# Constant rows of keys and queries written into the transposed stacks instead of being multiplied in

## The chip, the cores and the metric

The kernel runs on the 8 cores of one Trainium2 chip (two dies of four cores). Every core runs the same program on its own share of the output. The metric is the device time of the slowest core in microseconds (us). Five engines of a core matter here: TensorE (PE, with its weight loads shown as PEld), VectorE (DVE), ScalarE (ACT), GpSimd (POOL), and SyncE (SP), which issues the transfers.

## The reference

Two layers on a sequence of 2048 tokens of width 256. The first layer is a Mamba-2 mixer (`_L0_attn_ref`) and a mix of eight 256x256 factors, both on the normalised input. The second layer is causal attention with 16 query heads on 4 key heads, head width 16, beside a mixture of 16 experts with a shared one. What is computed around the change is this:

```python
    x = x + _L0_attn_ref(xn, ...) + _L0_ffn_ref(xn, ...)
    xn = _layernorm(x, axis=-1)
    ...
        q = _apply_rope(q, sin, cos, half)
        k = _apply_rope(k, sin, cos, half)
        qg = q.reshape(b, t, HKV, GROUP, DH)
        att = jnp.einsum('bthgd,bshd->bhgts', qg, k) / np.float32(np.sqrt(DH))
        att = jnp.where(causal[None, None, None, :, :], att, -jnp.inf)
        att = jax.nn.softmax(att, axis=-1)
```

## The kernel before, in words

Every core runs the whole mixer over all 2048 tokens and then the second layer for its own 256 tokens. `mixer_phase` is the first part (0 to 307 us of the span), `own_phase` the second (from 307.8 us on). Between them all engines meet at a barrier.

Keys and queries are stored with their head width across partitions, in `kT` and `qT`. A float32 product is made of reduced-precision parts, so a key of 16 numbers is laid out as 64 rows: four pieces, high and low parts repeated, in a stack (`kst` for keys, `qst` for queries) with tokens on partitions and 64 columns per head. PE transposes a stack tile of 128 tokens into 64 rows of a PSUM bank. Two more rows, 64 and 65, carry a constant: 1 for the keys, 0 for the queries. The queries' two rows are later overwritten by ACT (`shift_rows`) with the negative row maximum in two parts, so that the score product subtracts the maximum by itself.

A "fill" makes one PSUM bank of 66 rows by 512 tokens: `key_fill` or `query_fill` issues four transposes of 128 tokens (L124 for keys, L137 for queries), then `fixed_rows` issues four bf16 products (L116) whose weights are a tile `fixed` of two columns and whose moving operand is the identity. ACT or DVE then copies the 66 rows of the bank to `kT` or `qT`.

There are 24 fills, 12 for each half of the tokens:

- The first half lies at the end of `mixer_phase` (285.9 to 303.7 us), in steps c = 15 to 17 of its loop. The bank of every small step comes from a ring of two banks (`RING`, `bank_of`). The table `BESIDE` puts pairs of fills beside the other steps of the ring: `tr2` (second normalisation transposed, L1179 and L1180), `kv` (key and value projection, L1198) and others. Before PE begins slot n of the ring it waits until ACT or DVE (`BY_DVE`) has emptied slot n - 2. The fills of a pair go to ACT (`ka`, `qa`) and DVE (`kd`, `qd`) in turn.
- The second half lies in `own_phase` (320.5 to 338.7 us), in the list `LATE`. The loop over slots n runs on PE in the order `scores(n)` (L1642), one or two `maximum(u)` (L1620, with a mask product L1623), the values product of an earlier slot (L1659), and for n = 2 to 7 two fills. DVE reduces each maximum chunk (L1892) and so empties one of two banks. ACT makes the exponentials (L1782). From n = 8 on the experts' products (L102 to L104) join, and the first of them waits until all late fills are copied out.

The stacks are written by ACT and DVE (`key_stack`, `query_high`, `query_low`); in `mixer_phase` they lie inside the free tiles `conv` and `pre`.

Of the kernel before, what the change touches and what calls it, by code (L numbers as in the profile page):

```python
# [83 lines left out]
SROWS = PARTS * DH  # L84
OW = P // GQ
# [33 lines left out]

def key_fill(nc, s, kst, bank, m):  # L120

    g, n = divmod(m, KEYS // BANK)
    for j in range(BANK // P):
        nc.tensor.transpose(bank[0:SROWS, j * P:(j + 1) * P], kst[:, n * BANK // P + j, g].rearrange("p r n -> p (r n)"), s.ident[:])  # L124
    return fixed_rows(nc, s, bank, 0)


def key_place(kT, bank, m):

    g, n = divmod(m, KEYS // BANK)  # L130
    return kT[0:SROWS + 2, g, n * BANK:(n + 1) * BANK], bank[0:SROWS + 2, :]


def query_fill(nc, s, qst, bank, g):

    for j in range(GQ):
        nc.tensor.transpose(bank[0:SROWS, j * P:(j + 1) * P], qst[:, g * GQ + j, :], s.ident[:])  # L137
    return fixed_rows(nc, s, bank, 1)


def query_place(qT, bank, g):
    to = qT[0:SROWS + 2, g, :].rearrange("p (s h q) -> p h s q", h=GQ, q=SQ)
    return to, bank[0:SROWS + 2, :].rearrange("p (h s q) -> p h s q", h=GQ, q=SQ)

# [139 lines left out]
def mixer_phase(nc, a, s):  # L284

    ctx = ExitStack()
    with ctx:
# [43 lines left out]
        kst = conv[:].rearrange("p k l -> p (k l)")[:, 0:KEYS // P * HKV * SROWS].rearrange("p (t g r n) -> p t g r n", g=HKV, r=2, n=2 * DH)  # L331

        spare = pre[:].rearrange("p k l -> p (k l)")
        qst = spare[:, 0:H * SROWS].rearrange("p (h n) -> p h n", h=H)
        q_rot = spare[:, H * SROWS:H * (SROWS + DH)].rearrange("p (h d) -> p h d", h=H)
        q_parts = [spare[:, H * (SROWS + DH) + n * QW // 2:H * (SROWS + DH) + (n + 1) * QW // 2].rearrange("p (h d) -> p h d", h=H) for n in range(4)]
# [106 lines left out]
        def _(pool):  # L443
# [32 lines left out]
            nc.gpsimd.memset(s.fixed[:, 0, :], 1.0)  # L476
            nc.gpsimd.memset(s.fixed[:, 1, :], 0.0)
# [299 lines left out]
        def _(dve):  # L777
# [254 lines left out]
            for c in range(LAST_STEP):  # L1032
# [432 lines left out]
def own_phase(nc, a, s, out):  # L1465

    ctx = ExitStack()
    with ctx:
        def sb(name, shape, dt=F32):
            return ctx.enter_context(nc.sbuf_tensor(name, shape, dt))  # L1470
# [10 lines left out]
        qst, kst = sb("qst", [P, H, SROWS]), sb("kst", [P, KEYS // P, HKV, 2, 2 * DH])  # L1481
# [63 lines left out]
        def _(pool):  # L1545
# [3 lines left out]
            key_sums(nc, s, key_step)  # L1549
            pool.wait_ge(key_step, 4)  # L1550
# [30 lines left out]
        def _(pe):  # L1581
# [27 lines left out]
            def maximum(u):  # L1609
# [5 lines left out]
                if u == LAST_CHUNK[NPART // OT - 1] + 1:  # L1615
# [4 lines left out]
                i = nc.tensor.matmul(psum[:, bank, 0:w], qT[h][0:SROWS + 2, g, sp % SPH * P:(sp % SPH + 1) * P],  # L1620
                                     kT[first // KEYS][0:SROWS + 2, g, first % KEYS:first % KEYS + w], start=True, stop=not last)
# [4 lines left out]
            def shifts(p):  # L1626

                pe.wait_ge(shift_ready, p + 1)
                wait(pe, fin_out, misc_before("shift", p, "finish"))
                for n in range(SPH):  # L1630
                    i = nc.tensor.matmul(psum[SROWS:SROWS + 2, B_MISC, n * P:(n + 1) * P], shift[:, p % 2, n, :], ident[:], start=True, stop=True)  # L1631
                i.then_inc(shift_mm, 1)

            def scores(n):
# [4 lines left out]
                for j, at_col, w in unit:  # L1639
                    dst = psum[:, B_S + n % 2, at_col:at_col + w]  # L1640
                    diagonal = j // 2 >= h * SPH
                    i = nc.tensor.matmul(dst, kT[j * P // KEYS][0:SROWS + 2, g, j * P % KEYS:j * P % KEYS + P], qT[h][0:SROWS + 2, g, HALF - w:HALF],  # L1642
# [106 lines left out]
        def _(act):  # L1749
# [22 lines left out]
            def shift_rows(p):  # L1772
                g, h = PARTS_OF[p]
                act.wait_ge(shift_mm, p + 1)
                nc.scalar.activation(qT[h][SROWS:SROWS + 2, g, :], psum[SROWS:SROWS + 2, B_MISC, :], ACT.Copy).then_inc(shift_out, 1)
# [205 lines left out]
def program(nc, a, out):  # L1981
    with ExitStack() as ctx:
        def sb(name, shape, dt=F32):
            return ctx.enter_context(nc.sbuf_tensor(name, shape, dt))
# [21 lines left out]
        s.fixed = sb("fixed", [P, 2, 2], BF16)  # L2006
# [95 lines left out]
```

## Time and profile before

| | |
|---|---|
| Median of 3 timed runs | 478.01 us (477.67 to 520.13) |
| Profiled execution, its own time | 475.27 us |
| Its span, slowest core (core 7) | 473.5 us |
| Spans of the 8 cores | 470.2 to 473.5 us |
| PE busy | 444.9 us (94%) |
| DVE, ACT, POOL busy | 325.9, 224.6, 201.9 us |
| Mean granted TensorE clock, core 7 | 0.982 of full speed |

All stretches and rows in this document are of core 7 unless another is named. A row of the timeline gives the start in us from the span's start, the duration of the merged instructions, the engine, the line of the kernel, the operation, what it writes and reads, how many instructions are merged, and in square brackets how long the engine was idle before it and what ended that wait. "issue" means that the profile shows nothing that the engine waited for. For a merged group of n products the starts are spread over the duration, and one product alone is as long as its group in the list by source line says.

### The profile page before, as it was taken

The page shows a single profiled execution, that of the slowest core. Times are in us where ns is not written, and L with a number is a line of the kernel's source. Part 1 is how long each engine was busy: PE and PEld are TensorE (multiplying, and loading weights), DVE is VectorE, ACT ScalarE, POOL GpSimd, SP SyncE. Part 2 cuts the span into 40 slices and gives each one's busy share as a digit, 9 for nine tenths or more (in the row PEclk, how much of TensorE's full clock was granted, in tenths as well). Part 3 has the DMA queues.
Part 4 walks back from the last instruction along what each step waited for, and adds up shares of the span by engine and source line. Part 5 has one row for each costly group of instructions (what it writes and reads, how often), then busy time and mean ns, then how long its engine had stood idle before and what let it go on. Part 6 is the DMA issues. An engine that isn't in the chain of part 4 may idle for free. (4 is left out here: it accounts for less than half of the span.)

```text
span 473.5 us, 8950 instructions; the slowest of 8 cores (470.2 to 473.5 us)
## 1 busy us (share of the span) xinstructions
PE 444.9 (94%) x3216; PEld 322.5 (68%) x3216; DVE 325.9 (69%) x673; ACT 224.6 (47%) x474; POOL 201.9 (43%) x238
## 2 busy tenths in 40 slices
PE   5899899789999899997999989999999999999996
PEld 2755677567777677775777777665677767676774
DVE  3696878996779977879586753368666666666433
ACT  2257344256345482451753332335455555555553
POOL 6230424654334635373375653133234454444420
PEclk9799999999999999998999999989999999999998
DMA  8910000000000000000000000042112222222000
GB/s 213 287 62 14 1 1 1 1 2 0 1 0 2 1 1 1 0 2 0 1 1 2 0 2 0 1 123 67 36 36 68 68 68 69 69 68 71 31 2 24
DMA packets 7789, 16.54 MB, mean 35 GB/s; under 512 B 1217, under 2 KB 4162, under 8 KB 7618
## 3 DMA queue, kind: packets, MB, share of 16 engines
q1 hardware_dynamic: 7600, 15.93, 11.2%
q8 instruction: 27, 0.44, 0.4%
q14 instruction: 16, 0.13, 0.1%
q10 hardware_dynamic: 146, 0.03, 0.1%
HBM read 15.70 MB, written 0.26 MB: 34 GB/s over the span
## 5 line engine op out<-in xcount | busy, mean ns | idle before, releaser
L1892 DVE TENSOR_REDUCE part_max<-psum 128x1 f32<-128x512 f32 (+1 forms) x80 | 49.2, 633 | 30.1 <-PE psum L1620 22.9
L1782 ACT ACTIVATE probs<-psum 128x512 f32<-128x512 f32 (+1 forms) x80 | 44.3, 554 | 47.6 <-PE psum L1645 27.4
L517 POOL TENSOR_TENSOR zs<-yv,zs 128x512 f32<-128x512 f32 x16 | 21.8, 1364 | 97.7 <-DVE yv L929 95.0
L1555 POOL TENSOR_TENSOR ex_lo<-ex_raw,ex_hi 128x768 fp32r<-128x768 f32 x22 | 40.9, 1860 | 47.1 <-ACT ex_hi L1754 47.1
L829 DVE SCALAR_TENSOR_TENSOR conv<-pre,small,conv 128x512 f32<-128x512 f32 x60 | 51.0, 906 | 0.2
L507 POOL TENSOR_TENSOR scan<-scan,decay 128x512 f32<-128x512 f32 x16 | 26.5, 1658 | 32.1 <-DVE scan L910 32.0
L102 PE MATMUL psum<-stage 128*128 128x512 f32 (+1 forms) x80 | 34.7, 434 | 3.4 <-DVE stage L805 3.1
L682 ACT ACTIVATE yT<-psum 128x512 f32<-128x512 f32 x16 | 9.5, 596 | 55.6 <-PE psum L1264 55.6
L1659 PE MATMUL psum<-probs,values 128*32 128x128 f32 (+3 forms) x768 | 35.0, 256 | 0.0
L1572 POOL TENSOR_TENSOR h_lo<-gated,h_hi 128x256 fp32r<-128x256 f32 x22 | 16.2, 735 | 38.2 <-ACT h_hi L1830 38.2
L103 PE MATMUL psum<-stage 128*128 128x512 f32 (+1 forms) x80 | 31.9, 399 | 0.0
L677 ACT ACTIVATE scan<-psum 128x512 f32<-128x512 f32 x32 | 19.2, 599 | 26.7 <-PE psum L1223 26.6
L104 PE MATMUL psum<-stage 128*128 128x512 f32 (+1 forms) x80 | 31.7, 396 | 0.0
L1272 PE MATMUL psum<-wo,yT 128*128 128x256 f32 x128 | 30.5, 381 | 0.0
L1254 PE MATMUL psum<-scan 128*128 128x64 f32 x256 | 30.3, 272 | 0.0
L1254 PEld LDWEIGHTS psum<-scan 128*128 128x128 f32 x256 | 29.9, 192 | 0.0
L102 PE MATMUL psum<-xo_hi,ex_hi 128*128 128x256 f32 x88 | 29.1, 331 | 0.0
L1659 PEld LDWEIGHTS psum<-probs,values 128*32 128x32 f32 x768 | 16.2, 108 | 15.9 <-issue 12.8
L1272 PEld LDWEIGHTS psum<-wo,yT 128*128 128x128 f32 x128 | 23.7, 190 | 3.1
L1967 DVE SCALAR_TENSOR_TENSOR xn<-psum,comb,xn 128x256 f32<-128x256 f32 x44 | 19.1, 476 | 9.5 <-PE psum L104 9.5
L104 PE MATMUL psum<-xo_hi,ex_lo 128*128 128x256 f32 x88 | 24.6, 280 | 0.0
L103 PE MATMUL psum<-xo_lo,ex_hi 128*128 128x256 f32 x88 | 24.6, 279 | 0.0
(285 smaller groups left out, 1204.1 us busy)
## 6 DMA issues: line engine op xcount, KB each, us to landing
ex_raw<-in_experts SPq DMA_DIRECT2D x22, 384.0 KB, 3.2
scan<-in_factors SPq DMA_DIRECT2D x1, 2048.0 KB, 16.2
x<-in_u SPq DMA_DIRECT2D x3, 512.0 KB, 18.6
xc<-in_w_xbc SPq DMA_DIRECT2D x1, 640.0 KB, 9.3
zs<-in_w_zdt SPq DMA_DIRECT2D x1, 520.0 KB, 6.9
x<-in_u SPq DMA_DIRECT2D x2, 256.0 KB, 4.4
wo<-in_w_out SPq DMA_DIRECT2D x1, 512.0 KB, 20.3
k_parts<-in_w_own SPq DMA_DIRECT2D x1, 274.0 KB, 6.2
```

Of the source, the lines that this page charges most:

```text
L102: nc.tensor.matmul(out, w_hi, m_hi, start=first, stop=False)
L103: nc.tensor.matmul(out, w_hi, m_lo, start=False, stop=False)
L104: return nc.tensor.matmul(out, w_lo, m_hi, start=False, stop=last)
L507: nc.gpsimd.tensor_tensor(heads_of(xw), heads_of(xdt), decay[:, b % 2, 1, heads_at(n)].unsqueeze(2).broadcast_to([P, NH, HD]), ALU.mult).t ...
L517: nc.gpsimd.tensor_tensor(zs[:, b % 2, j, :], yv[:, c % 2, :], zs[:, b % 2, j, :], ALU.mult).then_inc(y_ready, 1)
L829: nc.vector.scalar_tensor_tensor(conv[:, n, :], pre[:, n, w:w + BLK], conv_w[:, n, w:w + 1], conv[:, n, :], ALU.mult, ALU.add).then_inc(co ...
L1254: i = nc.tensor.matmul(psum[:, B_YD, here], lmat[:, c % 2, h * P:(h + 1) * P], xdt[:, here], start=False, stop=h == NH - 1)
L1272: i = nc.tensor.matmul(psum[:, B_CB, 0:D], yT[:, c % 2, k, :], wo[:, k, :], start=k == 0, stop=k == KI - 1)
L1555: nc.gpsimd.tensor_tensor(w_lo[:, e % WRING, :], w_raw[:, e % RAWS, :], w_hi[:, e % WRING, :].bitcast(F32), ALU.subtract).then_inc(w_lo_re ...
L1659: i = nc.tensor.matmul(psum[head * OW:(head + 1) * OW, B_PV, P - w // GQ:P], vst[:, g, j, :], pr[:, :, head, :], start=j == 0, stop=j == ( ...
L1782: nc.scalar.activation(probs[:, n % PRING, 0:w], psum[:, B_S + n % 2, 0:w], ACT.Exp, scale=float(DH) ** -0.5).then_inc(prob_ready, 1)
L1892: nc.vector.tensor_reduce(part_max[:, p % 2, sp % SPH, first // BANK:first // BANK + 1], psum[:, MAX_BANKS[u], 0:w], AX, ALU.max).then_inc ...
```

## The change

The stacks get two more columns for each head: 66 instead of 64 (`SCOLS = SROWS + 2`). The two columns hold the constants 1 (keys) and 0 (queries). Each transpose now takes 66 columns and so writes all 66 rows. The products of `fixed_rows`, 4 for each of the 24 fills, and the tile `fixed` with its two settings on POOL are gone. Four settings of the new columns are added: in `mixer_phase` two on DVE (ahead of the copy of the key stack and of the low parts of the queries), in `own_phase` two on POOL (ahead of the setting of `cand`). PE gets one new wait, for `cand_set`, ahead of the first late fill. Copies into the stacks now step by 66 columns.

```diff
+SCOLS = SROWS + 2
...
-    return kst[:, :, :, rep, :], s.k_parts[:, tiles].rearrange("p t g n d -> p t g (n d)").bitcast(F32)
-
-
-def fixed_rows(nc, s, bank, n):
-
-    for j in range(BANK // P):
-        i = nc.tensor.matmul(bank[SROWS:SROWS + 2, j * P:(j + 1) * P], s.fixed[:, n, :], s.ident_b[:], start=True, stop=True)
-    return i
+    return kst[:, :, :, rep * 2 * DH:(rep + 1) * 2 * DH], s.k_parts[:, tiles].rearrange("p t g n d -> p t g (n d)").bitcast(F32)
...
-        nc.tensor.transpose(bank[0:SROWS, j * P:(j + 1) * P], kst[:, n * BANK // P + j, g].rearrange("p r n -> p (r n)"), s.ident[:])
-    return fixed_rows(nc, s, bank, 0)
+        i = nc.tensor.transpose(bank[0:SCOLS, j * P:(j + 1) * P], kst[:, n * BANK // P + j, g, :], s.ident[:])
+    return i
...
-        nc.tensor.transpose(bank[0:SROWS, j * P:(j + 1) * P], qst[:, g * GQ + j, :], s.ident[:])
-    return fixed_rows(nc, s, bank, 1)
+        i = nc.tensor.transpose(bank[0:SCOLS, j * P:(j + 1) * P], qst[:, g * GQ + j, :], s.ident[:])
+    return i
...
-            nc.gpsimd.memset(s.fixed[:, 0, :], 1.0)
-            nc.gpsimd.memset(s.fixed[:, 1, :], 0.0)
...
                 dve.wait_ge(q_hi, 1)
+                nc.vector.memset(qst[:, :, SROWS:SCOLS], 0.0)
...
                     dve.wait_ge(rope_done, NB // OT)
+                    nc.vector.memset(kst[:, :, :, SROWS:SCOLS], 1.0)
                     nc.vector.tensor_copy(*key_stack(kst, s, 0, 1)).then_inc(stack_dve, 1)
...
-        qst, kst = sb("qst", [P, H, SROWS]), sb("kst", [P, KEYS // P, HKV, 2, 2 * DH])
+        qst, kst = sb("qst", [P, H, SCOLS]), sb("kst", [P, KEYS // P, HKV, SCOLS])
...
             key_sums(nc, s, key_step)
+            nc.gpsimd.memset(kst[:, :, :, SROWS:SCOLS], 1.0)
+            nc.gpsimd.memset(qst[:, :, SROWS:SCOLS], 0.0)
             pool.wait_ge(key_step, 4)
             nc.gpsimd.memset(cand[:], FILL).then_inc(cand_set, 1)
...
                 kind, n = LATE[i]
+                if i == 0:
+                    pe.wait_ge(cand_set, 1)
```

PE in `own_phase`, around the first two late fills and the maxima after them (`kst` is the key stack, `fixed` the tile of constants, `stage` holds the first half of `kT` and `qT`; rows that repeat one shown are left out), before:

```order
L1585 MATMUL psum<-mask_q,ident_b 128x256 [waits max_out]
L1585 MATMUL psum<-mask_q,ident_b 128x256 x5
L124 MATMUL psum<-ident,kst 64x128 [waits k_stacked_dve,k_stacked_act]
L124 MATMUL psum<-ident,kst 64x128 x3
L116 MATMUL psum<-ident_b,fixed 2x128 x4
L124 MATMUL psum<-ident,kst 64x128 [waits k_stacked_dve,k_stacked_act,max_out]
L1642 MATMUL psum<-stage 128x384 [waits prob_ready,shift_out]
L1620 MATMUL psum<-stage 128x512 [waits max_out]
```

The same place with the change:

```order
L1581 MATMUL psum<-mask_q,ident_b 128x256 [waits max_out,cand_set]
L1581 MATMUL psum<-mask_q,ident_b 128x256 x5
L118 MATMUL psum<-ident,kst 66x128 [waits k_stacked_dve,k_stacked_act]
L118 MATMUL psum<-ident,kst 66x128 x3
L118 MATMUL psum<-ident,kst 66x128 [waits k_stacked_dve,k_stacked_act,max_out]
L1640 MATMUL psum<-stage 128x384 [waits prob_ready,shift_out]
L1618 MATMUL psum<-stage 128x512 [waits max_out]
```

Each fill loses its four products of 2 rows, the transposes write 66 rows, and the products ahead of the first fill wait for `cand_set` too; the order is otherwise the same.

POOL at the start of `own_phase`, where the last block of keys is rotated and `cand` is set, with the change:

```order
L172 TENSOR_TENSOR key_rot<-rope_parts 128x16x8
L1544 MEMSET kst 128x32x2
L1545 MEMSET qst 128x16x2
L1547 MEMSET cand 128x40 [waits key_step]
L182 TENSOR_TENSOR k_parts<-key_rot,k_parts 128x16x16 [waits key_hi_ready,cand_set]
```

Before, the setting of `cand` followed the rotation directly; now two small settings stand between them.

## Rows read from the trace of the kernel before

**Rows 1.** The page: busy time by engine, share of the span, instructions.

```profile
PE 444.9 (94%) x3216; PEld 322.5 (68%) x3216; DVE 325.9 (69%) x673; ACT 224.6 (47%) x474; POOL 201.9 (43%) x238
```

**Rows 2.** Stretches: length, busy PE, PEld, DVE, ACT, POOL, granted clock, DMA share, GB/s.

```profile
285.00:307.00 22.00, 21.68 (x165) 16.41 (x164) 8.04 (x17) 7.05 (x21) 4.71 (x11) 1.00 0.00 1
320.00:339.00 19.00, 18.53 (x189) 11.80 (x190) 14.94 (x39) 10.41 (x22) 7.39 (x4) 1.00 0.19 63
339.00:380.00 41.00, 41.00 (x444) 30.12 (x444) 27.48 (x65) 22.29 (x46) 14.88 (x12) 1.00 0.17 50
```

**Rows 3.** The fixed products, by source line: duration ns min/median/max, first and last start.

```profile
L116 PE MATMUL psum<-ident_b,fixed x96: 217/218/219, 286.4 to 338.5; 128*2 128x128 bf16 x96
```

**Rows 4.** Timeline of the mixer's end, first fills and what follows.

```profile
285.91 0.60 PE L124 MATMUL psum<-ident,conv 128*64 128x128 f32 x4
286.44 0.20 PEld L116 LDWEIGHTS psum<-ident_b,fixed 128*2 128x2 bf16 x4 [0.20 <-issue]
286.44 0.38 PE L116 MATMUL psum<-ident_b,fixed 128*2 128x128 bf16 x4
...
286.75 0.63 PE L124 MATMUL psum<-ident,conv 128*64 128x128 f32 x4
286.86 0.59 ACT L641 ACTIVATE stage<-psum 66x512 fp32r<-66x512 f32 x1 [3.32 <-PE psum L116]
...
287.63 0.33 PE L1179 MATMUL psum<-ident,xn 128*128 128x128 f32 x1
...
288.22 0.64 PE L1264 MATMUL psum<-ident,zs 128*128 128x128 f32 x4
...
288.69 0.60 PE L124 MATMUL psum<-ident,conv 128*64 128x128 f32 x4
```

**Rows 5.** Timeline: a ring step that waits for a DVE copy.

```profile
298.49 0.69 DVE L971 CAST stage<-psum 66x512 fp32r<-66x512 f32 x1 [1.10 <-PE psum L116]
...
299.23 0.36 PEld L137 LDWEIGHTS psum<-ident,pre 128*64 128x64 f32 x4 [0.20 <-DVE stage L971]
```

**Rows 6.** Timeline: DVE and PE around the first late fills.

```profile
319.37 0.96 DVE L1944 COPY kst<-k_parts 128x1024 f32<-128x1024 f32 x1
...
320.25 1.93 DVE L1845 TENSOR_TENSOR own_r<-own_pj,own_cos 128x128 f32<-128x128 f32 x1
...
320.47 0.60 PE L124 MATMUL psum<-ident,kst 128*64 128x128 f32 x4 [0.64 <-DVE kst L1944]
...
322.62 0.42 DVE L1892 TENSOR_REDUCE part_max<-psum 128x1 f32<-128x256 f32 x1
...
323.09 0.19 PEld L1620 LDWEIGHTS psum<-stage 66*128 66x128 f32 x1 [0.17 <-DVE part_max L1892]
```

**Rows 7.** Timeline: DVE and PE to the last late fill and the first expert.

```profile
328.73 0.41 DVE L1892 TENSOR_REDUCE part_max<-psum 128x1 f32<-128x256 f32 x1
...
335.64 0.69 DVE L1949 CAST qT<-psum 66x512 fp32r<-66x512 f32 x1 [1.68 <-PE psum L116]
...
337.91 1.28 DVE L1892 TENSOR_REDUCE part_max<-psum 128x1 f32<-128x512 f32 x2
...
339.11 0.68 DVE L1949 CAST qT<-psum 66x512 fp32r<-66x512 f32 x1
...
339.94 0.36 PE L102 MATMUL psum<-xo_hi,ex_hi 128*128 128x256 f32 x1
```

**Rows 8.** Timeline: idle time where the new settings go, and one setting.

```profile
283.26 0.41 DVE L956 TENSOR_SCALAR xn<-x,mv,rstd 128x256 f32<-128x256 f32 x1 [0.78 <-POOL rstd L530]
...
310.52 0.13 POOL L1551 MEMSET cand<- 128x40 f32 x1
...
317.60 0.73 POOL L188 TENSOR_TENSOR k_parts<-key_rot,k_parts 128x256 fp32r<-128x256 f32 x1 [6.95 <-ACT k_parts L182]
```

**Rows 9.** Stretches (columns as in rows 2) in which the granted clock is low.

```profile
310.00:311.00 1.00, 1.00 (x5) 0.64 (x3) 1.00 (x4) 0.00 (x0) 0.59 (x3) 0.56 1.01 363
...
313.00:314.00 1.00, 1.00 (x8) 0.58 (x7) 0.12 (x1) 0.00 (x0) 0.00 (x0) 0.73 0.87 340
```

More of the change, by code:

```diff
@@ L123, in key_fill @@
     for j in range(BANK // P):
-        nc.tensor.transpose(bank[0:SROWS, j * P:(j + 1) * P], kst[:, n * BANK // P + j, g].rearrange("p r n -> p (r n)"), s.ident[:])
-    return fixed_rows(nc, s, bank, 0)
+        i = nc.tensor.transpose(bank[0:SCOLS, j * P:(j + 1) * P], kst[:, n * BANK // P + j, g, :], s.ident[:])
+    return i
 def key_place(kT, bank, m):
     g, n = divmod(m, KEYS // BANK)
-    return kT[0:SROWS + 2, g, n * BANK:(n + 1) * BANK], bank[0:SROWS + 2, :]
+    return kT[0:SCOLS, g, n * BANK:(n + 1) * BANK], bank[0:SCOLS, :]
 def query_fill(nc, s, qst, bank, g):
     for j in range(GQ):
-        nc.tensor.transpose(bank[0:SROWS, j * P:(j + 1) * P], qst[:, g * GQ + j, :], s.ident[:])
-    return fixed_rows(nc, s, bank, 1)
+        i = nc.tensor.transpose(bank[0:SCOLS, j * P:(j + 1) * P], qst[:, g * GQ + j, :], s.ident[:])
+    return i
 def query_place(qT, bank, g):
-    to = qT[0:SROWS + 2, g, :].rearrange("p (s h q) -> p h s q", h=GQ, q=SQ)
-    return to, bank[0:SROWS + 2, :].rearrange("p (h s q) -> p h s q", h=GQ, q=SQ)
+    to = qT[0:SCOLS, g, :].rearrange("p (s h q) -> p h s q", h=GQ, q=SQ)
+    return to, bank[0:SCOLS, :].rearrange("p (h s q) -> p h s q", h=GQ, q=SQ)
 def own_projection(nc, s, bank, t):
@@ L329, in mixer_phase @@
         pre, conv = sb("pre", [P, XT, HALO + BLK]), sb("conv", [P, XT, BLK])
-        kst = conv[:].rearrange("p k l -> p (k l)")[:, 0:KEYS // P * HKV * SROWS].rearrange("p (t g r n) -> p t g r n", g=HKV, r=2, n=2 * DH)
+        kst = conv[:].rearrange("p k l -> p (k l)")[:, 0:KEYS // P * HKV * SCOLS].rearrange("p (t g n) -> p t g n", g=HKV, n=SCOLS)
         spare = pre[:].rearrange("p k l -> p (k l)")
-        qst = spare[:, 0:H * SROWS].rearrange("p (h n) -> p h n", h=H)
-        q_rot = spare[:, H * SROWS:H * (SROWS + DH)].rearrange("p (h d) -> p h d", h=H)
-        q_parts = [spare[:, H * (SROWS + DH) + n * QW // 2:H * (SROWS + DH) + (n + 1) * QW // 2].rearrange("p (h d) -> p h d", h=H) for n in range(4)]
+        qst = spare[:, 0:H * SCOLS].rearrange("p (h n) -> p h n", h=H)
+        q_rot = spare[:, H * SCOLS:H * (SCOLS + DH)].rearrange("p (h d) -> p h d", h=H)
+        q_parts = [spare[:, H * (SCOLS + DH) + n * QW // 2:H * (SCOLS + DH) + (n + 1) * QW // 2].rearrange("p (h d) -> p h d", h=H) for n in range(4)]
         bT, cT = sb("bT", [P, 2, BLK]), sb("cT", [P, 2, BLK])
@@ L1619, in maximum @@
                 bank = MAX_BANKS[u]
-                i = nc.tensor.matmul(psum[:, bank, 0:w], qT[h][0:SROWS + 2, g, sp % SPH * P:(sp % SPH + 1) * P],
-                                     kT[first // KEYS][0:SROWS + 2, g, first % KEYS:first % KEYS + w], start=True, stop=not last)
+                i = nc.tensor.matmul(psum[:, bank, 0:w], qT[h][0:SCOLS, g, sp % SPH * P:(sp % SPH + 1) * P],
+                                     kT[first // KEYS][0:SCOLS, g, first % KEYS:first % KEYS + w], start=True, stop=not last)
                 if last:
@@ L1630, in shifts @@
                 for n in range(SPH):
-                    i = nc.tensor.matmul(psum[SROWS:SROWS + 2, B_MISC, n * P:(n + 1) * P], shift[:, p % 2, n, :], ident[:], start=True, stop=True)
+                    i = nc.tensor.matmul(psum[SROWS:SCOLS, B_MISC, n * P:(n + 1) * P], shift[:, p % 2, n, :], ident[:], start=True, stop=True)
                 i.then_inc(shift_mm, 1)
@@ L1774, in shift_rows @@
                 act.wait_ge(shift_mm, p + 1)
-                nc.scalar.activation(qT[h][SROWS:SROWS + 2, g, :], psum[SROWS:SROWS + 2, B_MISC, :], ACT.Copy).then_inc(shift_out, 1)
+                nc.scalar.activation(qT[h][SROWS:SCOLS, g, :], psum[SROWS:SCOLS, B_MISC, :], ACT.Copy).then_inc(shift_out, 1)
             def probabilities(n):
```

3 lines of the change are left out of this document (1 added, 2 removed).

## The prediction, made before the changed kernel ran

> **What bounds the kernel.** The page comes first: PE is busy 444.9 us (94% of the span), DVE 325.9, the others less [rows 1]. So PE is the candidate, but a share of the span says nothing about the places that the change touches. The stretches do: from 285 to 307 us (the mixer's end, 12 fills) PE is busy 21.68 of 22.00 us, from 320 to 339 us (12 late fills) 18.53 of 19.00, and from 339 to 380 us all 41.00 of 41.00 [rows 2]. In the first two, ACT and POOL are half idle or more. DVE is busy 8.04 of 22 us in the first, but 14.94 of 19 in the second: there a second engine is close behind. All three stretches ran at the full granted clock. PE time taken out of these stretches therefore moves the end, as far as the engines that empty PSUM banks keep up, and whatever is won by 339 us is kept, since PE then never rests for 41 us and the experts' weights are asked for by the progress of the work itself.
>
> **What a fill costs now.** There are 96 fixed products, four in each of 24 fills [rows 3]. Their 218 ns is the time of one product in the pipeline and not what each adds; what they add is read from starts. The four fixed products of the first fill start at 286.44 and the next fill starts at 286.75: 0.31 us. Ahead of them stands a pause of 0.20 us that nothing named ends [rows 4]. The second fill starts at 286.75 and the step behind it at 287.63, so a fill with its fixed products takes 0.88 us from start to start. What would four transposes alone take? The nearest row is the four of L1264: they start at 288.22 and the next fill starts at 288.69 [rows 4], 0.47 us. The difference is 0.41 us; for the first fill, 0.84 us long, it is 0.37. I take **0.40 us per fill**. The lower bound is 0.31 (the pause stays for another reason), the upper 0.41. For 24 fills PE loses 24 x 0.40 = 9.6 us of work (7.4 to 9.8).
>
> **Transposes of 66 columns.** This shape is not in the trace, but both neighbours are: four transposes of 64 columns (L124 at 286.75) take 0.63 us in the pipeline, four of 128 (L1264) take 0.64 [rows 4], so both start about 0.47 / 4 = 0.12 us apart. So two more columns cost nothing. A gain is excluded too, as the moving operand stays the same. The Trainium skill, page "TensorEngine Tiling (Array Packing)", section "Performance Considerations", speaks against the change: a stationary operand of up to 64 columns can use the array as two column tiles, for a speedup of up to 2, and 66 columns cannot. By that rule a transpose would be dearer by as much as the 0.12 us it takes now, which the third rival works out; the equal spacing of 64 and 128 columns speaks against it.
>
> **What the mixer's end keeps of it: 3.8 of 4.8 us.** The ring has two banks, so the third step of a run needs the bank of the first. With the change a fill's last transpose ends 0.63 us after its start; the copy begins 0.04 us later (now 286.44 + 0.38 = 286.82 to 286.86), takes 0.59 us on ACT [rows 4] and PE goes on 0.05 us after a copy (DVE's ends at 298.49 + 0.69 = 299.18, PE starts at 299.23 [rows 5]). That makes 0.63 + 0.04 + 0.59 + 0.05 = 1.31 us, while PE arrives after two fills, 0.94 us. So where a pair of fills is followed directly by a dependent step PE waits 0.37 us. Now the fill with fixed products arrives at 1.72 and does not wait. Walking through the 12 fills: `tr2` behind the pairs in c = 15 and c = 16 waits 0.35 and 0.37; the second query fill, behind `tr2` with its three copies on ACT, waits 0.33; two fills behind `kv` wait 0.07 each; a present wait of 0.20 [rows 5] goes. Together 0.35 + 0.37 + 0.33 + 0.14 - 0.20 = 1.0 us, and 12 x 0.40 - 1.0 = 3.8 us. What follows (the last normalisation, projection and barrier) waits on its own chain and only moves earlier.
>
> **What the late stretch keeps: 3.0 of 4.8 us.** PE waits for the key stack before the first fill, until 320.47 [rows 6]; nothing changes there. Then DVE decides twice.
> - In front: the maximum at 323.09 waits for a reduction that runs from 322.62 to 323.04, behind the stack copy (319.37) and a rotation of 1.93 us (320.25) on DVE [rows 6]. None of these depends on PE, so the maximum stays at 323.09 and the gain of the first two fills, 0.8 us, turns into a wait: about 0.17 + 0.8 = 1.0 us.
> - Near 330 us a bank waits for the reduction that ends at 329.14 now [rows 7] and moves less than PE: some 0.2 us.
> - Behind: the copy at 335.64 still waits 1.68 us for PE, so DVE moves with PE up to there. From then to 339.79 it works without rest (routing, two reductions, the last copy), and the first expert product at 339.94 waits for that copy [rows 7]. The last two fills, 0.8 us, gain nothing.
> So 4.8 - 0.8 - 0.2 - 0.8 = 3.0 us.
>
> **The additions, at nothing.** DVE's two settings of 64 and 32 numbers per partition: the next row with a size is POOL's 0.13 us for 40 numbers [rows 8]; each may cost 0.1 to 0.3 us. Behind them DVE is idle 0.78 us, waiting for POOL, before L956 [rows 8]; without that cover `tr2` would move by up to 0.4 us. POOL's two stand before `cand` (310.52). Queued behind are `cand` and L188, which begins at 317.60 after 6.95 us of idleness [rows 8]; PE's new wait for `cand` is met 9 us ahead of the first late fill at 320.47 [rows 6], and ACT uses it later still. Without that cover L188 and the key stack would be 0.3 us later. The two settings of `fixed` at the start ran beside a wait for DVE. The stack copies step by 66 instead of 64 columns in the same runs of 32 numbers: 0.96 us [rows 6] stays; a fifth more, my bound for an odd step, would put 0.2 us before the first late fill.
>
> **The sum.** 3.8 + 3.0 = 6.8 us. The profiled execution took 475.27 us, so 468.5; the median of the runs, 478.01, is 2.74 higher: **471.2 us**, 1.4% faster. A change under 2% (9.6 us) is about what a measurement of this kernel cannot tell from none.
>
> **Rivals.**
> - *Everything passes.* DVE and ACT keep up: 478.0 - 9.6 = 468.4 us. For it: PE's dense rows [rows 2]. Against it: the wait at 323.09 exists already [rows 6]. 8%.
> - *DVE paces the whole late stretch.* At 14.94 of 19 us busy [rows 2] it has 4 us of slack, in pieces. If it uses them elsewhere, only the mixer's part is left: 478.0 - 3.8 = 474.2 us. Against it: the 1.68 us of idleness at 335.64 [rows 7]. 17%.
> - *Wider transposes cost double.* If each of 96 took 0.12 us more, PE would do 11.5 us more and 9.6 less, and the new waits would vanish: 478.0 + 1.9 = 479.9 us, slower than before. It decides from 6.8 / 96 = 0.07 us per transpose. For it: 66 columns pass the half of the array. Against it: 128 columns have the same spacing as 64 [rows 4]. 3%. By the Trainium skill's rule of column tiles this is what would happen.
> - *The granted clock falls.* Near 310 us PE ran at 1.2 instead of 2.4 GHz, after the barrier and some waits: four stretches of 1 us show 0.56, 0.50, 0.50 and 0.73 (the first and the last stand in [rows 9]). That is 0.44 + 0.50 + 0.50 + 0.27 = 1.7 us lost. The new waits at 320 to 323 us, 0.6 and 1.0, might bring one more such drop: 478.0 - 6.8 + 1.7 = 472.9 us. Against it: PE idled 0.64 us at 320.47 [rows 6] and the stretch stayed at 1.00 [rows 2]. 9%.
> - *Nothing comes of it.* The time saved returns as waits in both stretches: 478 us. Against it: all of rows 2. 3%.
>
> The forecast itself has the remaining 60%.
>
> **Range and chances.** With 0.31 us per fill the waits shrink too (the mixer keeps 3.7 - 0.5 = 3.2) and the late stretch keeps about 2.4: 472.4. Taken together with the DVE rival only 3.2 is left: 474.8. With 0.41 and everything passing, 9.8: 468.2. So 468.2 to 475.0 holds the forecast, the first two rivals and the clock. Faster by over 2% (under 468.45) needs the first rival and a little luck: 0.05. Slower by over 2% (over 487.6) is in none of the cases: 0.01. Within 2%: 0.94.
>
> **What would show it.** The rows of L116 and their pauses gone, four transposes 0.47 us from start to start with 66 columns; 285 to 307 shorter by 3.8, with PE waits of 0.3 to 0.4 us for ACT's copies ahead of `tr2`; PE idle about 1.0 us before the maximum behind the first two late fills; the first expert product 6.8 us earlier, at 333.1, ended by DVE's last copy; the clock at 1.00 in all of it; POOL's L188 still waiting for ACT, and the distance from that expert product to the end as before. It would be wrong if a fill takes 0.8 us still (the pause belongs to the transposes), if the wait at 323 is missing, or if PE gains idle time behind 339 us.

## The result, and the profile after

The changed kernel takes **469.72 us** (median of 4 runs, 468.95 to 471.98) against 477.84 us for the kernel before on the same chip: a ratio of 0.986 (95% interval 0.982 to 0.991). Runs in which the cores of one die ran at a lower clock throughout (one of the four before, 520.13 us) are left out of every ratio here. The forecast was 471.2 us, 0.986 of the median it started from. Its place is right and so is most of its way, but one of its statements missed, two of its sizes were off in opposite directions, and one of its readings was right for a reason that it did not see.

The time is that of the slowest core, so the comparison is made by stretches that every core has. The landmarks are the first fill of the mixer's end, the first product of the own phase, the first late fill and the first expert product, all on PE; the table gives the time between them on the eight cores of the profiled execution, in us.

| stretch | before | after | gain | forecast |
|---|---|---|---|---|
| first fill to the own phase (12 fills) | 21.93 | 17.64 to 17.67 | 4.28 | 3.8 |
| own phase to the first late fill | 11.08 on 5 cores, 12.63 on 3 | 11.07 on 6, 12.68 on 2 | 0 on a like core | 0 |
| first late fill to the first expert product (12 fills) | 19.43 to 19.47 | 16.49 to 16.51 | 2.95 | 3.0 |
| from there to the end | 133.46 to 133.58 | 134.11 to 134.62 | -0.6 to -1.1 | 0 |

That makes 4.28 + 2.95 - 0.8 = 6.4 us; the mean core's span falls from 472.1 to 466.0, by 6.1. On core 7, the slowest before and shown below, the span goes from 473.5 to 466.0: the first fill begins 0.77 later (286.68 instead of 285.91), the four stretches give 4.28, 1.57, 2.97 and -0.55, together 8.3, so the span shrinks by 7.5. The 1.57 goes with the clock of the second stretch and falls on other cores in other runs.

The page of after (its slowest core, 4): busy time by engine, share, instructions. Against [rows 1] PE has 96 instructions and 7.6 us less, and DVE's work is the same.

```profile
PE 437.3 (93%) x3120; PEld 320.2 (68%) x3120; DVE 325.9 (70%) x675; ACT 224.2 (48%) x474; POOL 201.2 (43%) x238
```

The stretches of after on core 7 (columns as in [rows 2]). The first has 1.75 us in which PE rests, where it had 0.32; behind 339 us PE is as full as before. Since the work lies earlier now, the stretches hold other work at their ends: 0.74 of the 1.75 us is the wait at the barrier, which lay behind 307 us before.

```profile
285.00:307.00 22.00, 20.25 (x134) 16.38 (x132) 10.21 (x23) 7.76 (x23) 7.57 (x20) 1.00 0.06 21
...
320.00:339.00 19.00, 17.89 (x190) 13.26 (x189) 15.68 (x45) 10.55 (x23) 5.84 (x4) 1.00 0.15 43
339.00:380.00 41.00, 41.00 (x436) 29.72 (x435) 26.34 (x58) 23.07 (x48) 17.95 (x14) 1.00 0.22 64
```

The timeline of after at the first pair of fills, core 7, which answers [rows 4]. Eight transposes of 66 columns stand in one row: 1.04 us from the first start to the last end, one of them 0.27, so they start (1.04 - 0.27) / 7 = 0.11 us apart and a fill takes **0.44 us** instead of 0.84 to 0.88. No pause is left. The next pair, which meets no wait, confirms it: 289.90 - 289.03 = 0.87 us for two fills. Behind the first pair PE waits 0.25 us for ACT's copy of the first bank; without it the step would start at 286.68 + 0.88 = 287.56, so the bank costs 0.40 (0.15 lie under the modelled ends of the transposes).

```profile
286.68 1.04 PE L118 MATMUL psum<-ident,conv 128*66 128x128 f32 x8
...
287.32 0.59 ACT L633 ACTIVATE stage<-psum 66x512 fp32r<-66x512 f32 x1 [3.01 <-PE psum L118]
...
287.96 0.33 PE L1173 MATMUL psum<-ident,xn 128*128 128x128 f32 x1 [0.25 <-ACT stage L633]
...
289.03 1.04 PE L118 MATMUL psum<-ident,conv 128*66 128x128 f32 x8
289.90 1.03 PE L1276 MATMUL psum<-x,pick 128*128 128x256 f32 x4
```

The other two new waits of PE in the mixer's end (timeline, PE's rows), again behind copies that empty the ring's banks:

```profile
296.51 0.33 PE L1173 MATMUL psum<-ident,xn 128*128 128x128 f32 x1 [0.25 <-ACT stage L633]
297.91 0.63 PE L131 MATMUL psum<-ident,pre 128*66 128x128 f32 x4 [0.20 <-ACT xn2T L598]
```

The late stretch of after (timeline of core 7, PE and DVE), which answers [rows 6] and [rows 7]. The maximum behind the first two fills starts 2.60 us after the first fill (2.62 before: 323.09 - 320.47) and has become a wait of 0.89; near the end PE waits 0.92 and 0.16 for DVE. A pair of fills takes 319.60 - 318.79 = 0.81 us here.

```profile
315.37 1.91 DVE L1844 TENSOR_TENSOR own_r<-own_pj,own_sin 128x128 f32<-128x128 f32 x1
315.39 1.03 PE L118 MATMUL psum<-ident,kst 128*66 128x128 f32 x8 [0.65 <-DVE kst L1942]
...
317.52 0.42 DVE L1890 TENSOR_REDUCE part_max<-psum 128x1 f32<-128x256 f32 x1
317.99 0.51 PE L1618 MATMUL psum<-stage 66*128 66x512 f32 x1 [0.89 <-DVE part_max L1890]
...
318.79 1.06 PE L118 MATMUL psum<-ident,kst 128*66 128x128 f32 x8
319.60 0.36 PE L1640 MATMUL psum<-stage 66*128 66x256 f32 x1
...
327.26 0.69 DVE L1947 CAST qT<-psum 66x512 fp32r<-66x512 f32 x1 [0.65 <-PE psum L131]
330.61 0.38 PE L1618 MATMUL psum<-stage 66*128 66x256 f32 x1 [0.92 <-DVE part_max L1890]
331.89 0.36 PE L103 MATMUL psum<-xo_hi,ex_hi 128*128 128x256 f32 x1 [0.16 <-DVE qT L1947]
```

Before, the first pair went from 320.47 [rows 6] to this step, 1.71 us (the other five took 1.74 or 1.75). So a fill of the late stretch became 0.46 us shorter, one of the mixer's end 0.43 (a pair took 1.72).

```profile
322.18 0.45 PE L1642 MATMUL psum<-stage 66*128 66x384 f32 x1
```

The additions (timeline, core 7), which answer [rows 8]. POOL's two settings take 0.15 and 0.12 us, and POOL then still waits 5.36 us for ACT; behind DVE's setting there is the same 0.78 us of waiting for POOL as before.

```profile
284.04 0.41 DVE L948 TENSOR_SCALAR xn<-x,mv,rstd 128x256 f32<-128x256 f32 x1 [0.78 <-POOL rstd L522]
306.90 0.15 POOL L1544 MEMSET kst<- 128x64 f32 x1
306.98 0.12 POOL L1545 MEMSET qst<- 128x32 f32 x1
...
312.53 0.72 POOL L182 TENSOR_TENSOR k_parts<-key_rot,k_parts 128x256 fp32r<-128x256 f32 x1 [5.36 <-ACT k_parts L176]
```

### The profile page after: what moved, and what is told of

It is laid out like the page before. It is cut to its first block and busy times, and to the rows that moved or that the text cites. A ratio compares the mean times of both kernels' runs of the same rounds, so it can differ in the third digit from the quotient of the medians.

```text
span 468.6 us, 8761 instructions; the slowest of 8 cores (463.1 to 468.6 us)
## 1 busy us (share of the span) xinstructions
PE 437.3 (93%) x3120; PEld 320.2 (68%) x3120; DVE 325.9 (70%) x675; ACT 224.2 (48%) x474; POOL 201.2 (43%) x238
```

## The experiments

Three questions were open. Where do 0.6 to 1.1 us go behind the first expert product, where PE waits no more than before? What really holds DVE in the late stretch? And where did the pause of 0.20 us come from?

In what follows, "late" is the stretch from the first late fill to the first expert product, and "rest" is the one from there to the end, both over the eight cores of one profiled execution.

### Addresses: three runs

The change drops the tile `fixed` (8 bytes, in a place of 32) and makes the two stacks of the own phase larger. So all tiles behind `fixed` lie 32 bytes lower than before, and those behind the stacks (which grow by 384 bytes) 352 bytes higher than before. Theory A: the addresses make products slower, because tiles no longer lie on multiples of 64 bytes.

First run: after, with an unused tile of 32 bytes where `fixed` was.

```diff
+        s.pad = sb("pad", [P, 8])
         s.ident, s.ident_b = sb("ident", [P, P]), sb("ident_b", [P, P], BF16)
```

> The changed kernel with an unused tile of 32 bytes per partition in the place of the removed tile of constants, so that every later tile lies at a multiple of 64 bytes again as before. Measured so far, on all cores: from the first expert product to the end 133.5 us before and 134.1 to 134.6 after; the products with expert weights or moving expert weights start 2 to 3 ns further apart after. Theory A (addresses): the tiles after the removed one lie 32 bytes off a multiple of 64, and the products pay for it; with the pad that stretch takes 133.5 us again on every core, and the whole is 0.6 to 1.3 us faster than the changed kernel (mixer tiles moved too), near 468.7 us. Theory B (the work of DVE and ACT, which PE has caught up with, holds PE back a little everywhere): the stretch stays at 134.1 to 134.6 us and the time at 469.7. Under both, 17.66 us from the first fill to the own phase and 16.50 us from the first late fill to the first expert product.

Measured: ratio 0.989 (0.985 to 0.994). The rest took 133.91 to 134.30 us, the other stretches 17.65, 11.08 and 16.50. Theory A asked for 133.5 on every core and theory B for 134.1 to 134.6, so neither came out: multiples of 64 bytes are at most a part of it.

Second run: the kernel before, with the same unused tile ahead of the own phase's tiles.

```diff
+        pad = sb("pad", [P, 8])
         kT, qT = [s.kT[0], sb("kT", [P, HKV, KEYS], F32R)]
```

> The kernel before with an unused tile of 32 bytes per partition ahead of all tiles of the own phase, nothing else: they move by 32 bytes, the mixer's do not. Theory A: from the first expert product to the end 134.1 to 134.6 us instead of 133.5, with the fixed products still there; the first late fill to the first expert product stays near 19.45 and the mixer's end at 21.93. Theory B: 133.5 us, as before.

Measured once: 475.94 us; rest 133.77 to 134.21, where theory A had 134.1 to 134.6. So moved addresses alone, with the fixed products still there, cost 0.3 to 0.7 us, not as much as in the changed kernel.

Third run: after, with every other tile at its address of the kernel before; the two new stacks lie behind all of them.

```diff
-        qst, kst = sb("qst", [P, H, SCOLS]), sb("kst", [P, KEYS // P, HKV, SCOLS])
+        sb("qst_place", [P, H, SROWS]), sb("kst_place", [P, KEYS // P, HKV, 2, 2 * DH])
...
+        qst, kst = sb("qst", [P, H, SCOLS]), sb("kst", [P, KEYS // P, HKV, SCOLS])
...
+        s.pad = sb("pad", [P, 8])
```

> The changed kernel with unused tiles in the places of the removed tile and of the two old stacks, and the new stacks behind all other tiles of the own phase: every other tile has exactly the address that it has in the kernel before. After the first alignment run (134.0 on the average of cores from the first expert product to the end, against 133.5 before and 134.1 to 134.6 with the change) multiples of 64 bytes alone do not explain the stretch. Theory A in its second form (the addresses themselves, not only multiples of 64): 133.5 us on every core, as before. Theory B (the fills' saved time itself, by the order in which engines now meet): 133.9 to 134.6 us again. Under both 17.66 us for the mixer's end and 16.50 for the late stretch; time about 469.3 with A, 470 with B, beside 477.8 for the kernel before or as much lower as that is on this chip.

Measured: ratio 0.986 (0.983 to 0.989); rest 133.41 to 133.68 on seven cores, 133.87 on one. **The 0.6 to 1.1 us are the addresses.** The kernel's time hardly shows it (470.12 us), since 4 of 8 cores had the longer second stretch of some 12.65 us in the profiled execution. The rows by source line (duration in ns min/median/max, first and last start in us) show it as the distance from the first to the last product of one group on core 7. Before and the third run:

```profile
L102 PE MATMUL psum<-xo_hi,ex_hi x88: 276/320/388, 339.9 to 460.6; 128*128 128x256 f32 x88
L102 PE MATMUL psum<-stage x80: 244/395/794, 14.8 to 227.6; 128*128 128x512 f32 x72, 128*128 128x8 f32 x8
```

```profile
L103 PE MATMUL psum<-xo_hi,ex_hi x88: 276/320/388, 335.4 to 456.1; 128*128 128x256 f32 x88
L103 PE MATMUL psum<-stage x80: 244/395/794, 15.1 to 230.3; 128*128 128x512 f32 x72, 128*128 128x8 f32 x8
```

And after:

```profile
L103 PE MATMUL psum<-xo_hi,ex_hi x88: 277/322/388, 331.9 to 453.2; 128*128 128x256 f32 x88
L103 PE MATMUL psum<-stage x80: 244/401/794, 14.7 to 228.4; 128*128 128x512 f32 x72, 128*128 128x8 f32 x8
```

From the first to the last of 88 it is 120.7, 120.7 and 121.3 us; the medians differ by 2 and 6 ns. PE has the same waits in this part in all three (0.7, 0.5 and 0.4 us), so the loss lies in the pace of the products. The medians do not tell all of it: in the first run they were back at 320 and 395 ns, but the 88 products still took 121.1 us. Which addresses cost time, and why, stays open.

### The pause of the narrow products

Theory: the 0.20 us of pause belongs to stationary operands of 2 columns. Rivals: to the change between bf16 and f32, or to rows 64 and 65 of the bank as the target. The run is after, with four additional bf16 products ahead of each fill, into rows that the transposes then overwrite: 2 columns into rows 0 and 1 in the mixer's end, 66 columns into rows 0 to 65 in the late stretch.

```diff
+def probe(nc, s, bank, rows, cols):
+    for j in range(BANK // P):
+        nc.tensor.matmul(bank[rows, j * P:(j + 1) * P], s.ident_b[:, cols], s.ident_b[:], start=True, stop=True)
...
+                    probe(nc, s, bank, slice(0, 2), slice(0, 2))
                     i = key_fill(nc, s, kst, bank, q)
...
+                    probe(nc, s, bank, slice(0, SCOLS), slice(0, SCOLS))
                     last = key_fill(nc, s, kst, bank, n)
```

> The changed kernel with four bf16 products put back ahead of the four transposes of each fill, which overwrite what they write. In the mixer's end they have 2 columns and write rows 0 and 1 of the bank; in the late stretch they have 66 columns and write rows 0 to 65. It asks what the pause of 0.20 us ahead of the fixed products was. If it comes with narrow weights (2 columns), the mixer's fills show a pause before or after the products and the late ones none. If it comes with the change between bf16 and float32, both show it. If it comes with the position at row 64, neither does. Without a pause four such products cost about 4 x 0.06 = 0.24 us for a fill, with it 0.40 to 0.44: the mixer's end would take 17.66 + up to 4.3 us, the late stretch 16.50 + 1.5 to 3.0 us.

Measured once: 474.33 us. The mixer's end took 21.25 (3.6 more), the late stretch 17.50 (1.0 more; 1.5 to 3.0 had been expected). The timeline on core 7, mixer's end: the narrow weights stand behind a pause of 0.20 although they go to row 0.

```profile
285.70 0.63 PE L124 MATMUL psum<-ident,conv 128*66 128x128 f32 x4
...
286.26 0.20 PEld L117 LDWEIGHTS psum<-ident_b 128*2 128x2 bf16 x4 [0.20 <-issue]
286.26 0.38 PE L117 MATMUL psum<-ident_b 128*2 128x128 bf16 x4
...
286.58 0.63 PE L124 MATMUL psum<-ident,conv 128*66 128x128 f32 x4
```

The late stretch of the same run: bf16 beside f32 as well, but 66 columns wide, and no pause.

```profile
318.56 0.33 PEld L117 LDWEIGHTS psum<-ident_b 128*66 128x66 bf16 x4
318.67 0.39 PE L117 MATMUL psum<-ident_b 128*66 128x128 bf16 x4
...
318.89 0.60 PE L124 MATMUL psum<-ident,kst 128*66 128x128 f32 x4
```

From one fill's transposes to the next ones it is 286.58 - 285.70 = 0.88 us, the length of a fill before the change; less the 0.44 of the transposes, the narrow products cost 0.44. The wide ones cost 318.89 - 318.67 = 0.22; twelve times that is 2.6 us, of which the late stretch shows 1.0, as PE waits for DVE there anyway. So both rivals fall: the pause comes with the 2 columns. Not all of the difference lies ahead of the narrow products: from their start to the next transposes it is 286.58 - 286.26 = 0.32 us, 0.10 more than with the wide ones, though no idle time is shown there. The Trainium skill, page "TensorEngine Tiling (Array Packing)", section "Key Properties", says that a change of the tiling mode drains TensorE. The 0.20 us ahead of the narrow weights would fit that, if going from 66 to 2 columns is such a change; no run here shows whether it is.

### What holds DVE in the late stretch

At first the order of DVE's work was taken for it, as in the prediction. Two runs moved work. The first begins DVE's routing at slot 9 instead of 6 (`if n == 6` becomes `if n == 9` ahead of `route()`).

> The changed kernel with the routing of the experts on DVE (eleven small steps, 1.7 us) moved from slot 6 to slot 9 of its loop; nothing needs its result before slot 15. Theory (as predicted: DVE paces the end of the late stretch): PE's wait of 0.92 us before a maximum and of 0.16 us before the first expert product go, and the first late fill to the first expert product takes 15.4 us instead of 16.50. Rival (the copies themselves or PE pace it): it stays within 0.3 us of 16.50.

Measured once: 471.03 us; late 14.95 to 14.99, rest 135.15 to 135.6. So 1.53 us are gained in front, more than the theory's 1.1, and 0.9 given back on the mean of the cores, since the routing now stands ahead of another maximum. Timeline, PE, core 0:

```profile
338.54 0.38 PE L1618 MATMUL psum<-kT,qT 66*128 66x256 f32 x1 [0.80 <-DVE part_max L1890]
```

The second run also moves DVE's query rotation and stacks, and ACT's part of them, one slot later.

```diff
-                if n == 2:
+                if n == 3:
                     query_high()
...
-                if n == 1:
+                if n == 2:
                     query_first()
-                if n == 3:
+                if n == 4:
                     query_low()
+                if n == 3:
                     route_shifted()
-                if n == 6:
+                if n == 9:
                     route()
```

> The changed kernel with the routing on DVE moved from slot 6 to 9, as in the run before, and the rotation of the queries on DVE moved behind the copy of the first late fill (slot 2 instead of 1), with the two steps that need it one slot later. With the routing alone the late stretch took 14.97 us and the rest of the span 135.2, a wait of 0.8 us for DVE's reductions having come up behind it. Theory (DVE's sum of work from the first late fill to the third expert is what paces PE there, whatever the order): the wait of 0.9 us near the first late fills goes, but the sum of the late stretch and the rest stays within 0.4 us of 150.2. Rival (only the order is bad): the sum falls by 0.9 us, to 149.3.

Measured once: 469.71 us; late 13.76 or 13.77 on all cores, rest 135.14 to 135.58; the two together 148.9 to 149.35 instead of 150.6 to 151.1. That is the rival's sum: the order of DVE's work matters, and not its sum alone. A third run took the late copies away from DVE and gave them all to ACT (`late_by_dve` returns False).

> The changed kernel with all 12 late copies on ACT, none on DVE: 6 copies of 0.69 us leave DVE. Theory (DVE's sum of work paces PE in the late stretch): the late stretch takes 14.5 to 15.5 us instead of 16.50 and the rest stays at 134.1 to 134.6. Rival (ACT, busy 10.6 of 19 us now, becomes the bound, as both fills of a slot then wait for its copies of 0.59 us): 16.2 us or more, with PE waits ahead of fills for ACT's copies.

Measured once: 471.2 us; late 15.96 to 16.01, rest 134.12 to 134.64. It lies between theory and rival: six copies less on DVE gave only 0.5 us. PE still waits for DVE's maxima (0.90 and 1.10 us on core 7) and not for ACT's copies. That does not show that DVE's amount of work has no weight. Without the copies the routing runs earlier, and two of its steps, 0.19 us each in the kernel before, take 1.41 and 1.10 us. Each ends 0.04 to 0.06 us after a step of POOL (timeline of this run, core 7, POOL and DVE):

```profile
324.78 1.84 POOL L1551 TENSOR_TENSOR ex_lo<-ex_raw,ex_hi 128x768 fp32r<-128x768 f32 x1 [3.32 <-ACT ex_hi L1752]
325.25 1.41 DVE L1877 SCALAR_TENSOR_TENSOR chosen<-left,cand 128x32 f32<-128x32 f32 x1
...
326.75 1.27 POOL L1574 TENSOR_TENSOR w_o_lo<-w_o_raw,w_o_hi 128x512 fp32r<-128x512 f32 x1
326.98 1.10 DVE L1882 TENSOR_TENSOR comb<-chosen,tsum 128x32 f32<-128x32 f32 x1
```

So this run gave back some 2.1 us to POOL and does not settle what the copies are worth. It points at what else holds DVE, which the timeline of after shows too (core 7, POOL and DVE):

```profile
315.16 1.97 POOL L1551 TENSOR_TENSOR ex_lo<-ex_raw,ex_hi 128x768 fp32r<-128x768 f32 x1 [0.46 <-ACT ex_hi L1752]
315.17 0.28 DVE L1843 TENSOR_TENSOR own_r<-own_pj,own_cos 128x128 f32<-128x128 f32 x1
...
320.85 2.06 POOL L1551 TENSOR_TENSOR ex_lo<-ex_raw,ex_hi 128x768 fp32r<-128x768 f32 x1 [3.73 <-ACT ex_hi L1752]
...
321.37 1.59 DVE L1859 TENSOR_TENSOR lshift<-own_pj,lmax 128x32 f32<-128x32 f32 x1
...
328.06 1.27 POOL L1574 TENSOR_TENSOR w_o_lo<-w_o_raw,w_o_hi 128x512 fp32r<-128x512 f32 x1
328.85 0.52 DVE L1877 SCALAR_TENSOR_TENSOR chosen<-left,cand 128x32 f32<-128x32 f32 x1
```

The twin of `own_r` at 315.17 takes 0.28 us, the one at 315.37 (shown above) 1.91: it ends at 317.28, and POOL's step at 317.13. `lshift`, 32 numbers per partition, takes 1.59 and ends at 322.96, 0.05 after POOL's. `chosen` takes 0.52 instead of 0.19 and ends 0.04 after. All of this is shown as busy time and not as waiting. The rotation of 1.93 us in [rows 6] was the same thing: it ends at 322.18, and POOL's `ex_lo` at 322.04 (timeline of before, core 7):

```profile
320.23 1.81 POOL L1555 TENSOR_TENSOR ex_lo<-ex_raw,ex_hi 128x768 fp32r<-128x768 f32 x1 [0.45 <-ACT ex_hi L1754]
```

The Trainium skill, page "SBUF — State Buffer", section "SBUF: two separate sides", has the rule: a DVE instruction with two SBUF operands and a GpSimd instruction that reads SBUF share a pair of ports, whichever begins first has it to its end, and the other waits. These rows agree with it. The twin at 315.17 is not held, and there POOL's step is the longer one (1.97 instead of 1.82). A step with its one operand in PSUM is not held: the copy at 327.26 takes its usual 0.69 us, though POOL's third `ex_lo` runs from 326.27 to 328.09. Which of the two came first can't always be read from the starts: before, a DVE step of 0.75 us at 326.34 with two SBUF operands was not held by POOL's step shown from 326.26, which then took 2.49 us.

The test: after, order and places as they are, but POOL begins three steps only when DVE is through.

```diff
             for e in range(NE + 3):
...
+                if e == 0:
+                    pool.wait_ge(dve_rope, 2)
+                if e == 1:
+                    pool.wait_ge(route_shift, 1)
                 if e < NE:
                     split(e)
                 if e == 2:
+                    pool.wait_ge(comb_ready, 1)
                     pool.wait_ge(wo_hi_ready, 1)
```

> After, DVE's order and all places as they are, but POOL begins three subtractions (ex_lo of the first and of the second expert, w_o_lo) only when DVE has done its rotation of the queries, its shifted logits and its routing. Theory (POOL keeps DVE out): in the traces so far a DVE step with two SBUF operands that begins beside one of these POOL steps ends only when POOL's ends: own_r 1.91 us instead of 0.28, lshift 1.59 instead of 0.19, chosen 0.52 instead of 0.19, 3.36 us in all. With POOL held back they take 0.28, 0.19 and 0.19, the wait of 0.89 for the maximum behind the first two fills and that of 0.34 go, and the late stretch takes 14.0 to 15.0 us instead of 16.50; the rest stays at 134.1 to 134.6. Rival (DVE's order alone decides, and moving the query work later is what helped): the steps may be shorter, the late stretch stays at 16.0 or more.

Measured: ratio 0.983 (0.978 to 0.987), 467.57 us against 477.29; late **14.70 to 14.72** on all cores, rest 134.04 to 134.45. The timeline on core 7:

```profile
312.55 0.28 DVE L1848 TENSOR_TENSOR own_r<-own_pj,own_cos 128x128 f32<-128x128 f32 x1
312.76 0.28 DVE L1849 TENSOR_TENSOR own_r<-own_pj,own_sin 128x128 f32<-128x128 f32 x1
...
313.44 1.83 POOL L1551 TENSOR_TENSOR ex_lo<-ex_raw,ex_hi 128x768 fp32r<-128x768 f32 x1 [1.36 <-DVE own_rot L1851]
...
317.59 0.19 DVE L1864 TENSOR_TENSOR lshift<-own_pj,lmax 128x32 f32<-128x32 f32 x1
```

The rival (order alone, 16.0 or more) falls. POOL's hold on DVE is worth 1.79 us of the late stretch, as only the start of three POOL steps was changed and DVE's order was not. Order has its part beside it: on core 7 PE still waits 0.59 us for the maximum behind the routing and 0.16 for the last copy, and the run above with routing and query work moved had a late stretch of 13.77. It gained in both ways: on its core 7 `own_r` and `lshift` met no POOL step and took 0.28 and 0.19 us. The same cure in the kernel before:

> The kernel before, with POOL held back in the same three places. Theory: with the fixed products PE arrives later than DVE's results (its only wait there for a maximum is 0.17 us), so the same cure gives 0.1 to 0.5 us: late 18.9 to 19.35 instead of 19.45, the first expert product no longer behind DVE's last copy. Rival: POOL's steps cost the kernel before as much as after, late 18.0 or less.

Measured once: 476.84 us; late 19.21 to 19.23, 0.23 less than before (19.45 on the mean core). So POOL's hold was there all the time and nearly free; the shorter fills made it cost time.

### Both cures together

Two kernels: the other tiles at their old addresses, the query work one slot later (where it meets no POOL step), and the routing at slot 11 or at slot 9.

> After with three moves at once: every other tile at its address of the kernel before (the new stacks lie behind them), the query rotation and stacks of DVE and ACT one slot later, and DVE's routing at slot 11 instead of 6. Theory (DVE's order decides the late stretch, tile addresses decide the rest): mixer 17.65, own start 11.08 (12.65 on some cores), late 13.8, rest 1.1 below the 135.1 to 135.6 of the run with the routing at slot 9, because addresses give back 0.6 and the routing at slot 11 no longer stands before the maximum that PE waits 0.8 for: 133.4 to 134.2. Late and rest together 147.2 to 148.0 against 150.6 to 151.1 in after, so the time 466 to 467.5, about 3 us under after. Rival: the routing only finds another maximum to delay, late and rest together 148.5 or more, and the time 468 or more.

> The same as the run beside it, but DVE's routing at slot 9. Theory: late 13.8, rest 134.5 to 135.0 (addresses give back 0.6, the wait of 0.8 for the maximum stays): together 148.3 to 148.8, about 0.9 more than with slot 11. Rival: the wait of 0.8 is filled by other work, both kernels agree within 0.2 in late and rest together.

Measured on one chip: 466.93 us with slot 11, ratio **0.981** (0.978 to 0.984); 466.85 with slot 9, ratio 0.981 (0.979 to 0.984). By stretches: late 13.74 to 13.77 in both; rest 133.44 to 134.06 with slot 11 and 134.53 to 134.94 with slot 9. Late and rest together are 147.2 to 147.8 and 148.3 to 148.7, as expected, against 150.6 to 151.1 in after. The 41 us behind the first expert product, core 0 (columns as in [rows 2]), slot 11 and then slot 9:

```profile
328.53:369.53 41.00, 41.00 (x442) 29.90 (x443) 28.86 (x78) 22.39 (x47) 15.40 (x12) 1.00 0.16 51
```

```profile
329.05:370.05 41.00, 40.18 (x431) 29.46 (x432) 27.84 (x76) 21.92 (x45) 14.74 (x12) 1.00 0.16 50
```

The 0.8 us of difference in PE's busy time is the wait for the maximum. The kernel's time does not show it: the slowest core is decided by the two stretches that vary from core to core and run to run. The mean span of a core does show most of it, 462.5 against 463.1 us (and 472.0 for the kernel before on that chip). So slot 11 beats before by 9.5 us on the mean core and, by late and rest together, after by 3.5 (147.4 against 150.9 on the mean core); its interval overlaps that of after, which was measured on another chip.

## Why the prediction was right, and where not

- **What bounds it.** Right: PE time taken out of the two stretches moved the end, as far as the copies and DVE kept up.
- **The fill.** The term was mis-sized: 0.43 us in the mixer's end and 0.46 in the late stretch, above its upper bound of 0.41. It was taken from the transposes of L1264, which start 0.12 apart; those of 66 columns start 0.11 apart in runs of eight, and in the late stretch the step behind a pair starts 0.06 us sooner still. The pause did go with the fixed products.
- **Wider transposes at nothing.** Right. The rows by source line show one of 66 columns at 272 ns (median, x32) and its weight load at 112, where 64 columns had 273 and 111. The Trainium skill, page "TensorEngine Tiling (Array Packing)", section "Performance Considerations", lets a stationary operand of up to 64 columns count for two column tiles; these rows show that the transposes of 64 columns here had no gain of that kind which those of 66 could lose.
- **The mixer's end, 3.8.** It kept 4.28. The waits were foretold in place and cause (0.35, 0.37 and 0.33 forecast; rows 0.25, 0.25 and 0.20, which by the starts of the steps cost 0.40, 0.40 and 0.37). Net of the wait that went, waits cost about 1.2 us where 1.0 was forecast. The fills gave 12 x 0.425 = 5.1 instead of 4.8. A gain of 0.4 was not in the sum at all: behind four of the pairs stand products of L1282 (L1276 after), and the step behind these starts 0.1 us sooner after them than before; why is not shown. So 5.1 + 0.4 - 1.2 = 4.3.
- **The late stretch, 3.0.** It kept 2.95, but by luck to that extent, as two errors cancel. The fills gave 12 x 0.46 = 5.5 instead of 4.8; the losses were 2.6 instead of 1.8. In front 0.9 was lost (0.8 forecast) and near 330 us 0.3 (0.2), in a weight load that waits 0.34. The end lost 1.4 where 0.8 stood, 0.33 of it in `chosen`, held by POOL, which was not so before (0.19). The reading of the front was short too: the prediction took 1.93 us for DVE's own work, and it was 0.28 us held by POOL. Read so, the front's figure would have been the same, and the cure visible at once.
- **"Whatever is won by 339 us is kept".** This step failed. PE had no new waits there, but 0.6 to 1.1 us were lost, as every tile moved: removing `fixed` was costed as instructions and never as a change of addresses. The error in the mixer (+0.5) and this one (-0.8) nearly cancel, which is luck.
- **The additions at nothing.** Right as far as the rows show: the settings are hidden by the waits shown above, the stack copy still takes 0.96 us, `cand` is set at 307.04, 8 us ahead of the first late fill.
- **The rivals.** DVE pacing the late stretch was half true (2.6 of 5.5 us), in part through POOL. The clock did not fall in the late stretch (1.00 from 315.39 to 331.89). "Everything passes" would have needed the addresses and the order of the last section.
- **The remaining 1.5 us** between 471.2 and 469.7 are no step's. The forecast took 6.8 us off and the stretches lost 6.4, while the medians are 8 us apart: the first fill began anywhere from 283.4 to 287.2 us in one execution of after, and the second stretch has two lengths.

## What to carry to other kernels

When instructions leave a dense stretch of the bounding engine, look for what they were hiding: here the shorter fills brought forward a hold of POOL on DVE that had cost 0.23 us before and 1.8 after. A step that takes several times as long as its twin of the same shape (1.91 against 0.28) was not slow here but held, so look at what ends with it. A tile removed or enlarged moves every tile behind it; put them back once before a loss of some tenths of a per cent is put down to anything else.

## What the hardware showed that was not expected

- **Addresses.** With tiles moved by multiples of 32 bytes the 88 products of `xo_hi` took 0.6 us more from the first to the last on core 7 (median 322 against 320 ns each); with the old addresses the loss was gone.
- **Narrow weights.** Four products with 2 columns cost 0.44 us, with a pause of 0.20 in the weight loads ahead of them; with 66 columns the same products cost 0.22 and show no pause.
- **POOL and DVE.** A DVE step with two SBUF operands that POOL held ended 0.04 to 0.15 us after POOL's step, whatever its own size: 1.59 us for 32 numbers per partition. The profile shows it as busy.
- **Two lengths of one stretch.** Between the barrier and the first late fill the same instructions take 11.08 or some 12.65 us, by core and run. The granted clock tells them apart: after, cores 7 and 4 (columns as in [rows 2]; 1.00 is 2.4 GHz, and in its lowest microseconds core 4 has 0.50, which is 1.2 GHz). What decides it on a core stays open.

```profile
304.30:315.30 11.00, 10.32 (x70) 6.61 (x70) 8.61 (x21) 4.41 (x8) 4.93 (x14) 1.00 0.50 131
```

```profile
305.00:317.00 12.00, 11.78 (x70) 7.12 (x69) 8.09 (x19) 3.80 (x7) 4.62 (x13) 0.86 0.43 120
...
308.00:309.00 1.00, 1.00 (x6) 0.75 (x6) 0.92 (x3) 0.00 (x0) 0.00 (x0) 0.50 1.28 264
```
